# Edge logits of a graph attention kernel: index lists loaded from ScalarE's queue instead of SyncE's

## What was changed

The load of `ix` moves from SyncE's queue to ScalarE's. The first two lists are loaded at the start of the stage; after the copy of the gathered values of a chunk, ScalarE issues the load of the list of the chunk two further on, into the buffer whose gathers have just landed. The last two of these loads reach past the end of `srcE`, so it gets 32 more columns, which GpSimd sets to zero, and ScalarE waits for these loads at the end of the stage.

```diff
-        srcE = sb(logit, "srcE", [P, TU], I32)
+        srcE = sb(logit, "srcE", [P, TU + 2 * 16], I32)
...
@@ SyncE
                             sp.dma_start(hib[:, s], hib_d[units, :].rearrange("u e -> (u e)").partition_broadcast(P)).then_inc(rows_in[s], 16)
-                            reused(sp, gathered[s], n * (16 * (CT - VT)), n)
-                            sp.dma_start(ix[:, s], srcE[:, bass.ds((n * S + s) * CT + VT, CT - VT)]).then_inc(ix_in[s], 16)
                         pipeline(sp, S, CHUNKS, [(0, load)])
@@ GpSimd
+                        nc.gpsimd.memset(srcE[:, TU:], 0).then_inc(iotas, 1)
@@ VectorE
-                        dve.wait_ge(iotas, 2)
+                        dve.wait_ge(iotas, 3)
@@ ScalarE
+                        for s in range(S):
+                            act.dma_start(ix[:, s], srcE[:, s * CT + VT:(s + 1) * CT]).then_inc(ix_in[s], 16)
                         act.wait_ge(column_ready, 1)
...
                         def keep(n, s):
                             act.wait_ge(gathered[s], n * (16 * (CT - VT)) + 16 * (CT - VT))
                             nc.scalar.copy(aE[:, bass.ds((n * S + s) * CT + VT, CT - VT), 0:H], gs[:, s]).then_inc(kept[s], 1)
+                            act.dma_start(ix[:, s], srcE[:, bass.ds((n * S + s + S) * CT + VT, CT - VT)]).then_inc(ix_in[s], 16)
                         pipeline(act, S, CHUNKS, [(0, onehot), (1, keep)])
                         for s in range(S):
                             act.wait_ge(kept[s], CHUNKS // S)
+                            act.wait_ge(ix_in[s], 16 * (CHUNKS // S + 1))
...
-                phase(rows_to_edges, ((srcR, srcE[:]),), "B")
+                phase(rows_to_edges, ((srcR, srcE[:, 0:TU]),), "B")
```

## What the kernel has to compute

```python
# N = 6250 nodes, 106250 edges (sorted by dst), H = 4 heads of 128
xp = jnp.einsum('ni,hio->hno', x, Wh)
a_src = jnp.einsum('hno,ho->hn', xp, att_src)
a_dst = jnp.einsum('hno,ho->hn', xp, att_dst)
e = a_src[:, src] + a_dst[:, dst]          # the edge logits
e = jnp.where(e > 0, e, NEG_SLOPE * e)
alpha = segment_softmax(e, dst)
out_h = segment_sum(alpha * xp[:, src], dst)
...
# then an output projection, layer norms and a feed-forward of 8 experts
```

## Where the time went without the edit

| | |
|---|---|
| median of 3 runs | 2962.28 us (2958.71 to 2963.19) |
| the profiled execution | 2960.97 us |
| its span in the trace | 2959.3 us |
| PE busy | 2371.7 us (80%) |
| DVE busy | 2066.0 us (70%) |
| POOL busy | 1727.2 us (58%) |
| ACT busy | 1249.8 us (42%) |
| the edge-logits stage, from first to last load of rows and indices | 275.4 to 640.5 us |

### Its profile

One profiled execution on the slowest core, in us unless ns is written; L12 is line 12 of the kernel. 1 busy time (PEld: TensorE's weight loads), 2 busy tenths in 40 slices (PEclk: granted clock), 3 DMA queues, 4 the chain that ended last, 5 costly groups with the idle time before them and its releaser, 6 DMA issues. The chain is left out here.

```text
span 2959.3 us, 62840 instructions
## 1 busy us (share of the span) xinstructions
PE 2371.7 (80%) x15524; PEld 1868.2 (63%) x15525; DVE 2066.0 (70%) x5171; ACT 1249.8 (42%) x2890; POOL 1727.2 (58%) x1721
## 2 busy tenths in 40 slices
PE   5994777771078888888888888869999985999998
PEld 2442777770068878878888787835555543666665
DVE  5884666668688888888888888858777763333333
ACT  0111666640135555555555555524444431333333
POOL 4773665641057777777777777712343444666665
PEclk8996999995579999999999999989999997999999
DMA  3553776740057777777777777744545533875775
GB/s 104 129 129 105 207 214 197 212 145 0 1 141 198 200 201 200 201 199 201 203 200 202 202 199 200 200 142 139 135 131 148 136 94 105 218 147 109 124 127 95
DMA packets 297368, 461.74 MB, mean 156 GB/s; under 512 B 142079, under 2 KB 156463, under 8 KB 297250
## 3 DMA queue, kind: packets, MB, share of 16 engines
q0 software_dynamic: 103360, 276.41, 37.9%
q1 hardware_dynamic: 172736, 158.27, 20.7%
q10 hardware_dynamic: 21174, 25.90, 2.5%
HBM read 394.30 MB, written 70.57 MB: 157 GB/s over the span
## 5 line engine op out<-in xcount | busy, mean ns | idle before, releaser
L870 POOL DMA_INDIRECT g<-xp_d,ix x832 | 843.8, 1014 | 255.6 <-issue 207.2
L954 PE MATMUL psO<-g,wh 128*128 x5568 | 722.5, 281 | 0.0
L954 PEld LDWEIGHTS psO<-g,wh 128*128 128x128 f32 x5568 | 685.0, 197 | 0.0
L950 PE MATMUL psO<-first,onehot 128*128 128x134 f32 x1856 | 321.3, 297 | 184.3 <-ACT first L936 171.8
L936 ACT ACTIVATE first<-g,first 128x128 f32 x928 | 320.0, 392 | 331.1 <-SPq L852 327.4
L932 ACT ACTIVATE wh<-onehot,d 128x128 f32<-128x128 f32 x928 | 316.5, 388 | 202.7 <-DVE onehot L899 105.0
L950 PEld LDWEIGHTS psO<-first,onehot 128*128 128x128 f32 x1856 | 256.0, 197 | 223.4 <-ACT first L936 204.2
L608 PE MATMUL psV<-t,loT 128*128 128x196 bf16 x2088 | 262.1, 258 | 90.5 <-DVE acc L580 72.7
L901 DVE TENSOR_TENSOR wh<-onehot,d 128x512 f32<-128x512 f32 x464 | 321.0, 692 | 15.9
L543 POOL DMA_INDIRECT gs<-as_d,ixC x232 | 223.3, 963 | 153.4 <-DMA ixC<-srcE 89.3
L918 DVE TENSOR_TENSOR acc<-acc,psO 128x263 f32 x464 | 196.5, 423 | 135.0 <-PE psO L954 120.1
(11 more groups left out here) (277 smaller groups left out, 3812.5 us busy)
## 6 DMA issues: line engine op xcount, KB each, us to landing
x10E<-dlb_d SPq DMA_DIRECT2D x58, 512.0 KB
lob<-lob_d SPq DMA_DIRECT2D x58, 384.0 KB
hib<-hib_d SPq DMA_DIRECT2D x58, 384.0 KB
g<-xp_d,ix POOLq DMA_INDIRECT x832, 3.8
xp_d<-xp ACTq DMA_DIRECT2D x49, 258.0 KB, 4.6
xpF<-xp_d SPq DMA_DIRECT2D x49, 258.0 KB
xl_d<-xlF ACTq DMA_DIRECT2D x49, 256.0 KB, 5.3
x10E<-in_x SPq DMA_DIRECT2D x48, 256.0 KB, 4.8
```

The source lines that it names most:

```text
L870: pool.indirect_dma_start(g[:, s, k].rearrange("p h o -> p (h o)"), None, xp_d, bass.IndirectOffsetOnAxis(ap=ix[:, s, k:k + 1], axis=0)).t ...
L950: nc.tensor.matmul(psO[:, s % 4, 0, 0:HD + 6], onehot[:, w, k], first[:, w, k], start=(k == 0), stop=(k == UT - 1))
L954: last = nc.tensor.matmul(psO[:, s % 4, bank, at:at + HD + 1], wh[:, w, k, h - 1], g[:, bass.ds(slot_of, 1), k, h].rearrange("p a o -> p ( ...
```

## On the chip

The edit cost 0.75% of the run time.

| | before | after |
|---|---|---|
| median | 2960.49 us (4 runs) | 2982.30 us (4 runs, 2979.11 to 2986.76) |
| ratio to before | | 1.0075 [1.0055, 1.0094] |
| span of the profiled execution | 2959.3 us | 2985.1 us |
| first row load to last copy of gathered values | 275.4 to 655.1 us | 276.6 to 676.9 us |

The kernel became slower by 22 us, 0.75%. The loss lies in the edge-logits stage: between its first and its last copy of gathered values 363.0 us (292.1 to 655.1) became 383.7 us (293.2 to 676.9). That is 6.37 and 6.73 us for one chunk, and 20.7 us in 57 chunks.

What follows compares the result with a forecast made beforehand. The prediction took the edge-logits stage to be held by waits, 6.4 us a chunk with no engine full. It took 43 us off for GpSimd's waiting and added about 3 us at the end: 40 us less, 2922 us, range 2888 to 2963 us.

Steps and rivals of the forecast that it cites:

- The stage takes 6.4 us a chunk, no engine fills that, and a loop over two chunks remains: Edge-logits stage, 58 chunks: 6.4 us each, GpSimd working 4.9 us of it; the change leaves a loop over two chunks.
- The lists need 2.9 us from issue to the first gather: Edge-logits loop: index load to first gather 2.9 us, within 13.1 us for two chunks; lists never behind rows.
- Half of GpSimd's 1.5 us of waiting a chunk goes, 43 us: Edge-logits stage: half of GpSimd's 1.5 us wait for index lists goes, 0.74 x 58 = 43 us gained.
- SyncE's queue loses its wait of 197 us: Edge-logits stage: SyncE's 197.1 us wait for gathers goes, row loads start earlier, VectorE's 87.9 us wait mostly goes.
- The loads at the end cost 3 us: End of edge-logits stage: waiting for the last loads on ScalarE's queue costs about 3 us.
- If it ends slower, then because gathers land 5 us or later and ScalarE's one-hots delay the load: Edge-logits stage: free rows fill DMA engines, index load waits too; 7.0 us a chunk, 35 us more, 2997 us; slower 0.15.
- The 5.1 us of landing: Edge-logits loop: gathered values landed 5.1 us after the last gather was prepared, while row loads ran; gain needs shorter landings.

## Afterwards

### Why the prediction was wrong

The prediction was 2922 us, a gain of 40 us. The kernel took 2982 us, a loss of 22 us, outside its range.

**The main cause.** With two buffers everything turns in a loop of two chunks: load a list of 2 KB, prepare four gathers, let them land, load the next list. Before the change SyncE waited for the gathers, issued the list, and issued 1.3 MB of rows 0.7 to 1.0 us behind it. Where no rows were still on their way, such a list released its first gather after 2.7 us (median of 20). That held for two lists in three; 16 of 48 were issued just behind rows and took 6.6 us (median). On ScalarE's queue nearly every list starts beside rows or into them: of those that GpSimd waited for none took more than 5.8 us, but few were quick (median 4.5 us), and over 48 chunks the mean from a list's issue to its first gather rose from 4.0 to 4.9 us. Five measurements carry this, as ratios to the kernel before:

- With the load moved and SyncE still waiting for the gathers, lists and rows started together, the lists took 5.1 us, and the kernel took 1.0155 [1.0138, 1.0172] of the kernel before.
- With the same, and a second, unused copy of the list put ahead of the rows on SyncE's queue, the lists from ScalarE's queue took 3.9 us in the mean (2.8 us for the 21 that no rows stood before), and the kernel 1.0016 [1.0006, 1.0025]. So it isn't ScalarE's queue.
- With the list left on SyncE's queue but put behind the first 512 KB of rows, the lists took 4.8 us, they were issued 1.2 us later, and the kernel took 1.0145 [1.0125, 1.0165]. So it doesn't take a second queue.
- With the list read in place, without any load, the kernel took 0.9874 [0.9857, 0.9890]: the loop is what the stage waits for.
- With four list buffers, all loads still on ScalarE's queue, it took 0.9863 [0.9847, 0.9879]: a late list costs only where it is waited for.

The Trainium skill states in "DMA: Bandwidth & Descriptors", section "Issuing engines are not separate DMA queues", that transfers interleave on the same 16 engines whichever engine issued them, and that a second issuing engine "will only save the time on the sequencer it takes to initiate the DMA". These runs agree: ahead of the rows a list took 2.8 us from ScalarE's queue and 2.7 us from SyncE's, and beside them 5.1 us from ScalarE's.

The same page of the Trainium skill, section "Queues, rings and completion order", has each DMA engine go round its queues packet by packet. That would explain why 2 KB wait behind rows of another queue. In the changed kernel's stretch of 300 to 640 us the transfers of the two queues read (queue, packets, MB, share of 16 engines):

```profile
q1 hardware_dynamic: 21813, 66.18, 60.2%
...
q10 hardware_dynamic: 7200, 0.11, 1.2%
```

From these rows, an estimate: the 50 lists of the stretch are 144 packets each, 9 on each of 16 engines, and a row packet takes 0.602 x 16 x 340 / 21813 = 0.15 us; one row packet ahead of each list packet makes 1.4 us. The lists measured 2.4 us more (5.1 us beside the rows, 2.7 us ahead of them). The turn-taking is thus argued, not shown, and does not explain all of it; that the start beside rows costs the time is shown.

**Step by step.**

- *The stage takes 6.4 us a chunk, no engine fills that, and a loop over two chunks remains.* Right. With the list read in place a chunk took 5.7 us, with four list buffers 5.5 us.
- *The lists need 2.9 us from issue to the first gather, a constant in the loop; they no longer stand behind 1.3 MB of rows in the same queue.* This step failed. The 2.9 us belonged to a list that went ahead of its rows. It was read from a stretch in which the DMA engines were 15% and then 43% busy, and taken over to one in which they are 93% busy. The lists that had stood behind rows in the queue, one in three, did lose their 6.6 us; the others, the greater number, lost their lead. The mean of all lists went from 4.0 to 4.9 us.
- *Half of GpSimd's 1.5 us of waiting a chunk goes, 43 us.* GpSimd's idle time between two chunks was 1.54 us before and 1.90 us after: up by a quarter, not down by half.
- *SyncE's queue loses its wait of 197 us, rows come earlier, and VectorE's 87.9 us of waiting for rows mostly go.* VectorE still waited 85.5 us for rows, and SyncE's queue waited 257.5 us for ScalarE instead. With the load moved, setting the rows free was worth 0.8% (1.0155 against 1.0075), half of what the slower lists cost. The traces show 23 of 48 lists that then land while GpSimd prepares another chunk's gathers (2 of 48 with SyncE waiting), and four that travel between two batches of rows in 2.5 to 3.3 us. Without lists it was worth nothing (0.9874 against 0.9872). So, without lists, holding the rows back costs nothing, and with them the wait had done a service: it kept the rows off two lists in three.
- *The loads at the end cost 3 us.* The stage's end became 1.5 us longer by the trace: half the size.
- *If it ends slower, then because gathers land 5 us or later and ScalarE's one-hots delay the load.* It did end slower, but by another way. The 5.1 us of landing was one chunk's; the mean before was 4.5 us. Gathers landed sooner, 4.0 us after the last was prepared instead of 4.5 us. ScalarE's later issue was real but small, 0.3 us in two chunks or 8 us in 29 pairs. That the load itself would travel slower was not among the terms.

Of the 22 us, by the two traces: the lists' part +0.87 us, the later issue +0.28 us and the shorter landing -0.52 us make 0.63 us for two chunks, 18 us in 29 pairs; between the first and the last copy the traces show 20.7 us. 1.5 us came at the end of the stage. The sizes of single parts depend on each other, as a late list shifts what the gathers meet. What the few us in earlier and later stages come from is left open; they are within the spread of the runs.

### What to carry to other kernels

Before a small load is moved to another queue, look at what it runs beside: a transfer's time read from a trace holds for the traffic of that moment, and a wait that seems to block a queue may be what clears the road for a small transfer that others wait for. If a 2 KB load stands in a loop, issue it ahead of the bulk loads, or take it out of the loop: two more buffers of 16 bytes a partition gave 1.4% here, where the move alone lost 0.75%. When a queue's wait is to be removed, ask whether anything ends later because of it; SyncE's wait for the gathers was worth nothing once the lists were out of the way.

### What the runs showed of the hardware that was not expected

- 0.7 to 1.0 us of lead is enough if the engines are clear of earlier rows: a list of 2 KB issued that long ahead of 1.3 MB of rows, and more than 4.5 us behind the last issue of rows, took 2.5 to 3.1 us (41 lists that GpSimd waited for, from either queue). Issued together with the rows it took 5.1 us in the mean, and issued 0.5 to 2.3 us behind them 5.3 to 7.1 us (29 lists), whatever its lead on the next rows. The rows were the same bytes in all cases.
- ScalarE's load can leave ahead of a copy that stands before it in the program. Timelines of ScalarE and its queue in the changed kernel:

```profile
457.84 0.49 ACTq L636 DMA_DIRECT2D ixC<-srcE  x1
458.32 0.19 ACT L635 COPY acc<-gs 128x16 f32 x1
```

The load was issued 0.48 us before the copy started: here the queue did not wait until ScalarE's activations were done.
